# A decoder layer on eight cores: the attention steps laid out anew over the engines' slots

**Profiler page.** How to read it: one execution, slowest core, us unless ns; L and a number is a source line. 1 busy time by engine, 2 the same in 40 slices (tenths; PEclk the granted TensorE clock), 3 DMA queues, 4 the chain that set the end, 5 groups by cost and what they waited for, 6 DMA issues and landing times.

```text
span 404.1 us, 13404 instructions; the slowest of 8 cores (397.8 to 404.1 us)
## 1 busy us (share of the span) xinstructions
PE 333.4 (82%) x4815; PEld 209.1 (52%) x4815; DVE 334.4 (83%) x1123; ACT 266.5 (66%) x761; POOL 205.8 (51%) x593
## 2 busy tenths in 40 slices
PE   8699999979999999999999999999999830025674
PEld 3344555546555556555565556556587610024664
DVE  5278889976999999999989999997555489999693
ACT  3325898975999899988998899888733541013320
POOL 1112246564668777777776866867762310472200
PEclk9899999995999999999999999999975895555858
DMA  2973965598756873455335445520000200000000
GB/s 65 193 145 83 116 123 101 114 194 105 115 91 89 118 113 84 83 119 121 81 85 104 90 98 83 71 67 5 3 2 0 104 1 1 0 2 5 2 5 28
DMA packets 90041, 30.38 MB, mean 75 GB/s; under 512 B 75768, under 2 KB 89080, under 8 KB 89848
## 3 DMA queue, kind: packets, MB, share of 16 engines
q1 hardware_dynamic: 89832, 29.45, 40.7%
q10 hardware_dynamic: 144, 0.07, 0.1%
HBM read 11.94 MB, written 0.26 MB: 30 GB/s over the span
## 4 chain that ended last, share of the span: by engine, by line
PE 54%; DVE 13%; issue 13%; ACT 12%; POOL 4%; DMA 2%; SPq 1%; POOLq 0%; DVEq 0%; ACTq 0%
PE psum L1210 14%; PE psum L1159 10%; ACT qk_parts L554 5%; ACT p L608 5%; PE psum L1241 5%; PE psum L1171 4%; PE psum L1216 3%; DVE nmax L800 3%; PE psum L1272 3%; PE psum L1082 3%; PE psum L1235 2%; DMA bias_t<-in_L_attn_b_proj 2%; PE psum L1328 2%; PE psum L1254 2%; DVE top L918 1%
## 5 line engine op out<-in xcount | busy, mean ns | idle before, releaser
L800 DVE TENSOR_REDUCE nmax<-psum 128x4 f32<-128x512 f32 x256 | 171.8, 676 | 13.6 <-PE psum L1210 12.2
L608 ACT ACTIVATE p<-psum 128x512 f32<-128x512 f32 x256 | 148.1, 611 | 18.8 <-PE psum L1216 17.7
L1210 PE MATMUL psum<-k,q 32*128 32x128 bf16 x1024 | 91.5, 217 | 10.2 <-ACT p L608 4.9
L1216 PE MATMUL psum<-q,k 32*128 32x128 bf16 x1024 | 95.0, 218 | 0.6 <-ACT p L608 0.5
L1210 PEld LDWEIGHTS psum<-k,q 32*128 32x128 bf16 x1024 | 55.6, 92 | 73.5 <-issue 37.9
L1159 PE MATMUL psum<-p,vp 128*32 128x256 f32 x1024 | 70.2, 391 | 0.2 <-ACT p L608 0.2
L1216 PEld LDWEIGHTS psum<-q,k 32*128 32x128 bf16 x1024 | 56.9, 93 | 3.6 <-ACT p L608 2.0
L479 POOL TENSOR_TENSOR qk_parts<-qk_rest,qk_parts 128x128 bf16<-128x128 f32 x32 | 14.6, 455 | 71.2 <-ACT qk_parts L554 71.2
L554 ACT ACTIVATE qk_parts<-psum 128x384 bf16<-128x384 f32 x64 | 27.9, 488 | 24.5 <-PE psum L1241 21.5
L1159 PEld LDWEIGHTS psum<-p,vp 128*32 128x32 f32 x1024 | 26.9, 110 | 18.6 <-issue 0.8
L1241 PE MATMUL psum<-w_qkv,xT_all 128*128 128x384 f32 x64 | 27.3, 507 | 0.0
(11 more groups left out here) (180 smaller groups left out, 741.0 us busy)
## 6 DMA issues: line engine op xcount, KB each, us to landing
xT_all<-in_xT SPq DMA_DIRECT2D x8, 256.0 KB, 4.2
x_all<-in_x SPq DMA_DIRECT2D x8, 256.0 KB, 3.4
cT_all<-in_ctxT SPq DMA_DIRECT2D x8, 240.0 KB, 3.6
c_all<-in_ctx SPq DMA_DIRECT2D x8, 240.0 KB, 3.6
iota_t<-const_iota SPq DMA_DIRECT2D x1, 1024.0 KB, 4.6
gel<-in_L_ffn_key_in SPq DMA_DIRECT2D x4, 128.0 KB, 7.4
k<-qk_parts SPq DMA_TRANSPOSE x32, 3.3
q<-qk_parts SPq DMA_TRANSPOSE x32, 3.6
```

What stands on the lines that cost most here:

```text
L608: nc.scalar.activation(p32[:, k, :], st_bank[k % 2][:, :], ACT.Exp, scale=SCALE).then_inc(s1["exp_ok"], 1)
L800: nc.vector.tensor_reduce(nmax[b % 2][:, MC * k:MC * k + MC], s_bank[k % 2][:, :].rearrange("q (g k) -> q g k", g=MC), AX.X, ALU.max, nega ...
L1210: last_s = mm(s_bank[at % 2][:, cols], q4[scored % DEEP][rows, slot, :], k4[scored % DEEP][rows, slot, :], start=True, stop=True)
L1216: last_st = mm(st_bank[k % 2][:, cols], k4[b % DEEP][rows, slot, :], q4[b % DEEP][rows, slot, :], start=True, stop=True)
```

**Starting point.**

| | before |
|---|---|
| median of three runs | 405.03 us |
| the profiled execution's own time | 405.89 us |
| its span on the slowest core | 404.1 us |
| TensorE busy | 333.4 us (82%) |
| VectorE busy | 334.4 us (83%) |
| ScalarE busy | 266.5 us (66%) |
| GpSimd busy | 205.8 us (51%) |
| mean granted TensorE clock, core 7 | 0.890 |

**Reference program.**

```python
def attn(x):                                  # 32 batches of 128 rows, 128 columns, 16 heads, HD = 4
    q, k, v = split(x @ w_qkv.T)              # q, k: two maps of 4 columns per head; v: 8 per head
    a1 = softmax(q1 @ k1.T * HD ** -0.5) @ v  # per head
    a2 = softmax(q2 @ k2.T * HD ** -0.5) @ v
    o = a1 - lam * a2                         # the head difference
    o = rms_norm(o) * sub_norm_w * (1 - LAMBDA_INIT)
    return o @ w_proj.T + b_proj
x = layernorm(x + attn(x))                            # y1 -> x1
x = layernorm(x + softmax(x @ ctx.T) @ ctx)           # s2, p2, pv2, y2 -> x2
# feed-forward: batch norm over all rows (xstats), top-8 product keys, gelu, weighted sum, layernorm
```

**Modification.** Only the attention pipeline is changed. TensorE's weighted products (`weigh`) stood in pairs in slots 0 and 4; now one run each stands in slots 0, 2, 4 and 6, and each odd slot holds one larger product (turn back, qkv, proj, pv2 with s2). The copy of the weighted products moves from slot 5 to slot 7, and turning them back goes from slot 7 to slot 1 of the next step. The PSUM banks are regrouped: bank 0 holds qkv, s2 and pv2; bank 1 the head outputs, proj and x2T; bank 2 oT, x1T, p2T and nmT. The head difference goes from VectorE to GpSimd: GpSimd first multiplies the second map's reciprocal sums by minus lambda, VectorE scales, and GpSimd adds. The low parts and the middle parts of q and k are made apart, those of k one step later. The cross attention comes one step earlier and the pipeline has one step fewer.

```diff
-        LAST1 = 12
+        LAST1 = 11
-        qkv_ps, p2T_ps, x2T_ps = bank[0][:, 0:384], bank[0][0:S, 0:128], bank[0][:, 128:256]
+        qkv_ps, s2_ps, pv2_ps = bank[0][:, 0:384], bank[0][:, 0:S], bank[0][:, 128:256]
-        nmT_ps, proj_ps, s2_ps = bank[2][0:2 * MAPS, 0:128], bank[2][:, 128:256], bank[2][:, 256:256 + S]
-        oT_ps, x1T_ps, pv2_ps = bank[2][:, 0:128], bank[2][:, 128:256], bank[2][:, 256:384]
+        proj_ps, x2T_ps = bank[1][:, 0:128], bank[1][:, 128:256]
+        oT_ps, x1T_ps, p2T_ps, nmT_ps = bank[2][:, 0:128], bank[2][:, 128:256], bank[2][0:S, 256:384], bank[2][0:2 * MAPS, 384:512]
...
 def _(pool):
+                b = i - 1
+                    pool.wait_ge(s1["mid_ok"], 2 * b + 2)
+                    nc.gpsimd.tensor_tensor(v[:, 1, :, K_LO, :], qk_rest[b % 2][:, 1, :, :], v[:, 1, :, MID_AT, :],
+                                            ALU.subtract).then_inc(s1["lo_ok"], 1)
+                b = i - 6
+                    pool.wait_ge(s1["rs_ok"], b + 1)
+                    second = rs[:, :, :].rearrange("p (b s) g -> p s b g", s=2)[:, 1]
+                    nc.gpsimd.tensor_scalar(second, second, neg_lam[:, :], None, ALU.mult).then_inc(s1["lamrs_ok"], 1)
...  (b = i - 8: ve1, nmu1, rstd1, x1)
+                b = i - 6
+                    pool.wait_ge(s1["oa_ok"], b + 1)
+                    a = oa[b % 2][:, :, :, :].rearrange("p (b s) g e -> p s b (g e)", s=2)
+                    nc.gpsimd.tensor_tensor(od[b % 2][:, :, :], a[:, 0], a[:, 1], ALU.add).then_inc(s1["od_ok"], 1)
...
 def _(act):
+                    b = i - 1
+                    if c == 0 and live(b):
+                        copy(qk_parts[b % 2][:, 1, :, K_MID, :], ...).then_inc(s1["mid_ok"], 1)
-                    if c == 5 and live(i - 5):
+                    if c == 7 and live(i - 5):
                         weighted_values(i - 5)
...
 def _(dve):
             def head_values(b):
-                dve.wait_ge(s1["rs_ok"], b + 1)
+                dve.wait_ge(s1["lamrs_ok"], b + 1)
+                wait(dve, s1["od_ok"], b - 1)
...
-                    b = i - 6
-                    if c == 3 and live(b):
-                        dve.wait_ge(s1["oa_ok"], b + 1)
-                        nc.vector.scalar_tensor_tensor(od[b % 2][:, :, :], a[:, 1], neg_lam[:, :],
-                                                       a[:, 0], ALU.mult, ALU.add).then_inc(s1["od_ok"], 1)
...
-                    b = i - 12
-                    if c == 7 and live(b):
+                    b = i - 11
+                    if c == 6 and live(b):
                         dve.wait_ge(s1["x2T_ps"], b + 1)
-                        wait(dve, s1["p2T_ok"], upto(i - 10))
                         nc.vector.bn_stats(xstats[:, b, :], x2T_ps).then_inc(s1["xst_ok"], 1)
...
 def _(pe):
             def weigh(b, n):
                 pe.wait_ge(s1["exp_ok"], upto(b, SLOTS, 2 * n + 2))
+                if n == 0:
+                    wait(pe, s1["pvs_ok"], b)
...
-                    if c in (0, 4) and live(i - 5):
+                    if c in (0, 2, 4, 6) and live(i - 5):
                         weigh(i - 5, c // 2)
-                        weigh(i - 5, c // 2 + 1)
+                    if c == 1 and live(b):          # b = i - 6
+                        wait(pe, s1["y1_ok"], upto(i - 8))
+                        wait(pe, s1["xst_ok"], upto(i - 12))
+                        turn_back(b)
...  (c == 2: oT; c == 3: qkv; c == 4: x1T, p2T; c == 5: proj, x2T; c == 6: nmT; c == 7: pv2, s2)
```

More of the change, by code:

```diff
@@ L409, in _ @@
                 piece(i, 3, c_all, ctx_in, rows_in, s1["pv2_ps"])
-                if i == B + 11:
+                b = i - 3
+                if live(b):
+                    sp.wait_ge(s1["nmT_ok"], b + 1)
+                    sp.dma_start(q4[b % DEEP][MAXROW:128:MAXSTEP, :, :], nmT[:, :]).then_inc(max_in, 16)
+                b = i
+                if live(b):
+                    sp.wait_ge(s1["lo_ok"], 2 * b + 1)
+                    wait(sp, s1["st_ps"], SLOTS * (b - DEEP + 1))
+                    turned(q4[b % DEEP][:, :, :], 0, b, qT_in)
+                if i == B + 10:
                     sp.wait_ge(s1["oa_ok"], B)
@@ new lines, in _ @@
+                b = i - 3
+                if live(b):
+                    m = nmax[b % 2][:, :].rearrange("p (a g s) -> p g a s", g=MC, s=MC)
+                    parts = nm_parts[:, :, :, :].rearrange("p g n (a s) -> p n g a s", s=MC)
+                    pool.wait_ge(s1["s_max"], upto(b, SLOTS, SLOTS))
+                    wait(pool, s1["nmT_ps"], b)
+                    nc.gpsimd.tensor_copy(parts[:, 0], m).then_inc(s1["mxh_ok"], 1)
+                    pool.wait_ge(s1["mxh_ok"], b + 1)
+                    nc.gpsimd.tensor_tensor(parts[:, 1], m, parts[:, 0], ALU.subtract).then_inc(s1["mxl_ok"], 1)
@@ new lines, in _ @@
+                b = i - 10
+                if live(b):
+                    pool.wait_ge(s1["mv2_ok"], b + 1)
+                    nc.gpsimd.tensor_scalar(ve2[:, :], mv2[:, 1:2], EPS, 1.0, ALU.add, ALU.mult).then_inc(s1["ve2_ok"], 1)
+                    nc.gpsimd.tensor_scalar(nmu2[:, :], mv2[:, 0:1], -1.0, 0.0, ALU.mult, ALU.add).then_inc(s1["nmu2_ok"], 1)
+                    pool.wait_ge(s1["ve2_ok"], b + 1)
+                    wait(pool, s1["x2_late"], b - X2_LATE)
+                    nc.gpsimd.tensor_tensor(rstd2[:, :], ve2[:, :], neg_half[:, 0:1], ALU.pow).then_inc(s1["rstd2_ok"], 1)
+                    if b < X2_LATE:
+                        pool.wait_ge(s1["nmu2_ok"], b + 1)
+                        pool.wait_ge(s1["rstd2_ok"], b + 1)
+                        nc.gpsimd.tensor_scalar(x2_of(b), y2[:, :], nmu2[:, :], rstd2[:, :], ALU.add,
+                                                ALU.mult).then_inc(s1["x2_ok"], 1)
@@ L490, in _ @@
[L490 to L502, removed]
@@ L636, in _ @@
                         if b >= 2:
+                            act.wait_ge(qT_in[b % 2], 16 * (b // 2))
+                        copy(v[:, 0, :, Q_HI, :], by_map(qkv_ps[:, 0:D]).unsqueeze(2).to_broadcast([T, MAPS, 3, HD]))
+                    if c == 4 and live(b):
+                        if b >= 2:
                             act.wait_ge(kT_in[b % 2], 16 * (b // 2))
-                            act.wait_ge(qT_in[b % 2], 16 * (b // 2))
-                        v = qk_parts[b % 2]
-                        copy(v[:, 0, :, Q_HI, :], by_map(qkv_ps[:, 0:D]).unsqueeze(2).to_broadcast([T, MAPS, 3, HD]))
                         copy(v[:, 1, :, K_HI, :], by_map(qkv_ps[:, D:2 * D]).unsqueeze(2).to_broadcast(
@@ L643, in _ @@
                         copy(vp[b % 6][:, :, 0:E], qkv_ps[:, 2 * D:3 * D].rearrange("p (h e) -> p h e", e=E)).then_inc(s1["v_ok"], 1)
-                    if c == 5 and live(i - 5):
-                        weighted_values(i - 5)
+                    b = i - 8
+                    if c == 5 and live(b):
+                        act.wait_ge(s1["x1T_ps"], b + 1)
+                        wait(act, s1["p2T_ps"], upto(i - 9))
+                        copy(x1T[:, :], x1T_ps).then_inc(s1["x1T_ok"], 1)
@@ new lines, in _ @@
+                    b = i - 9
+                    if c == 5 and live(b):
+                        act.wait_ge(s1["p2T_ps"], b + 1)
+                        copy(p2T[:, :], p2T_ps).then_inc(s1["p2T_ok"], 1)
+                    b = i - 6
+                    if c == 5 and live(b):
+                        act.wait_ge(s1["oss_ok"], b + 1)
+                        nc.scalar.activation(lnv[:, :], oss[:, :], ACT.Ln, scale=DOWN).then_inc(s1["lnv_ok"], 1)
+                        act.wait_ge(s1["lnv_ok"], b + 1)
+                        nc.scalar.activation(guess[:, :], lnv[:, :], ACT.Exp, scale=-0.5).then_inc(s1["guess_ok"], 1)
@@ L646, in _ @@
+                    b = i - 3
+                    if c == 6 and live(b):
+                        act.wait_ge(s1["nmT_ps"], b + 1)
+                        wait(act, max_in, 16 * b)
+                        copy(nmT[:, :], nmT_ps).then_inc(s1["nmT_ok"], 1)
+                    b = i
                     if c == 6 and live(b):
                         act.wait_ge(s1["rest_ok"], b + 1)
-                        v = qk_parts[b % 2]
-                        for n, at in enumerate((Q_MID, K_MID)):
-                            last = copy(v[:, n, :, at, :], qk_rest[b % 2][:, n, :, :].unsqueeze(2).to_broadcast([T, MAPS, 2, HD]))
@@ L652, in _ @@
-                        last.then_inc(s1["mid_ok"], 1)
-                    if c == 6:
-                        for lag, ps in ((3, "nmT_ps"), (7, "oT_ps"), (9, "x1T_ps")):
-                            if live(i - lag):
-                                act.wait_ge(s1[ps], i - lag + 1)
-                        if live(i - 3):
-                            wait(act, max_in, 16 * (i - 3))
-                            copy(nmT[:, :], nmT_ps).then_inc(s1["nmT_ok"], 1)
-                        if live(i - 7):
-                            copy(oT[:, :], oT_ps).then_inc(s1["oT_ok"], 1)
```

(120 more changed lines are left out.)

230 lines of the change are left out of this document (75 added, 155 removed).

**After the run.** New time over old: 1.164, so slower.

The changed kernel takes 478.91 us, the median of five executions (468.44 to 492.58), against 405.03 us before (402.47 to 407.76). Left out of the ratio are executions in which one die ran over 1% longer at a lower clock, or which lie over 1.5% above the fastest; the others (468.44 and 472.55 us of this kernel) give 1.164, with a 95% interval of 1.156 to 1.171. That is 16% slower where 3.5% faster was forecast. The profiled execution took 478.91 us; its slowest core, core 4, has a span of 476.9 us, the others 447.6 to 473.8.

The account below looks back on a forecast made before the run. The prediction took VectorE, with ScalarE close behind, to bound the kernel. About 10 us from 22 full steps, 2 from filling and draining and 2 from the removed step took 405 to 391 us, range 382 to 400.

Parts of the forecast that it names:

- the kernel is held by VectorE, with ScalarE close behind: Attention pipeline, 100 to 250 us: of 8.11 us a batch VectorE works 7.66 and ScalarE 7.31.
- a step of 7.65 us: Forecast time per batch in the fully loaded pipeline, 0.45 us less than before; about 10 us over some 22 steps.
- The statistics no longer wait for p2T: Column statistics on VectorE read x2T from bank 1, no longer waiting for the p2T copy: up to 0.43 us a batch.
- the head difference leaves VectorE: The head difference, 342 ns of VectorE, goes to GpSimd; counted as about 0.27 us because records overlap a little.
- four evenly spaced runs would keep the other engines fed: Weighted products, evenly spaced, should keep VectorE and ScalarE fed; ScalarE had lost 8.7 us waiting for the qkv product.
- GpSimd had room: GpSimd, busy 107.4 of 150 us, can take the head difference and a small product by lambda.
- The strongest way to the other side: Handoffs through VectorE, GpSimd and ScalarE's copy stall each batch 0.7 us beyond savings: about 411 us; slower by over 1%: 0.07.
- The removed last step: End of the attention pipeline: one step fewer was to save about 2 us.

**Why the prediction was wrong.**

The main cause is that the new layout gives TensorE more work per step (8.6 us of its own where the whole step took 8.15) and makes it the limit, at the full clock and far more at the low one. Two losses follow, about equal on the slowest core, whose span went from 404.1 to 476.9 us.

**The step at the full clock: 8.15 to 8.95 us.** Over the nineteen steps from batch 12 to batch 31 this is 15 us. TensorE's products other than scores now come in eight places of a step instead of five, and by the chains they take 5.70 us instead of 5.11. Of these 0.6 us, 0.28 are the weighted products in four runs instead of two; the rest is mostly the qkv product, which stands alone (0.84 us, 0.66 behind another large product), and the transposes, which no longer stand in one burst. In the old layout the four separate runs alone left the step at 8.15 us (407.7 us in all, ratio 1.006) and the chain TensorE throughout: they filled the room that TensorE had. What came on top in the new layout lengthened the step. With the copy of the turned row maxima moved behind ScalarE's exponential of slot 7 the new step was 8.6 us, so ScalarE's leg between two steps was worth 0.3 us. With the head difference put back on VectorE as well it stayed at 8.6 us, and the chain was TensorE throughout, so the other 0.5 us is TensorE's own work. Taking work off TensorE didn't help in this layout: with the weighted products in pairs again the step was 9.1 us, and the chain went through VectorE and ScalarE.

**The low clock.** In the kernel before, the clock between 40 and 160 us was 0.96 to 1.00 of full on all cores. In the changed one it was 0.54 to 0.80: it fell to its lower level at 40 to 62 us (on one core at 17) and stayed there for 48 to 120 us, at 13 to 14 us a step. Cores of one execution give the price: core 2 had 48 us of it and started batch 31 at 294.7 us, core 4 had 106 us and started it at 313.9, so a microsecond at the low clock cost 0.33 us, and 106 of them 35 us. That is about half of the slowest core's 73. The strongest evidence is the kernel with the late copy of the row maxima, where core 0 kept its clock but for 7 us and ended at 423.8 us and core 5 lost it for 116 us and ended at 470.3, in the same execution. The rest of the 73 us is the 15 us of longer steps, some 14 us in the stretch from batch 31 to the end (149 us before, 163 on this core, about 154 on the others), and some 9 us before batch 12.

Why the clock stays low is shown only in part. What holds it there isn't gaps: TensorE was busy for 50.00 of 50 us while its clock was low. What makes it fall may be gaps: in the five microseconds before the fall TensorE was busy for 3.4 to 4.2 us on the seven cores of the changed kernel that fell after 40 us, and for 3.1 to 3.3 us on the three cores of the kernel before whose clock fell at about 90 us and came back within 10. The kernel before with its filler removed had smaller gaps (4.22 and 4.40 us busy of five) and lost nothing (404.5 us); no run gave the old layout gaps as deep at 40 to 60 us. How deep they are doesn't decide how long the clock stays low: in the new layout with the late copy one core fell after five microseconds with 4.38 us busy and stayed low for 116 us, while the kernel before fell after 3.10 and was back within 10. It isn't the division of the weighted products alone: the kernel before with its four runs apart took 407.7 us, with clocks of 0.93 to 1.00. But within the new layout the division matters: with the runs in pairs the longest low stretch was 34 us and the next 20.5 (473.8 us in all), with pairs and the late copy the longest was 27 us (455.2 us). Idle matmuls in every slot of four early steps gave 462.6. The Trainium skill describes a clock gate that follows TensorE's recent activity (TensorE: Matmul & The Clock Gate, What's actually happening). The records agree that the clock has two levels, but a TensorE whose records fill the whole time was left at the lower one for over 100 us here, so a busy engine in the profile isn't enough to foresee the clock.

Point by point:

- That the kernel is held by VectorE, with ScalarE close behind, is the step that failed. VectorE was busy for 47 of 50 us, but TensorE for 48, and the prediction never added up TensorE's work. That work was some 7.9 us a step (an estimate: 8.14 us in the old layout with its runs apart, where TensorE is the whole chain, less the 0.27 which that adds). So a step of 7.65 us was out of reach even if the new layout had cost TensorE nothing. The chain already ran mostly through TensorE (54% of the span). Taking 0.7 us a batch off VectorE left it idle 16% of the time from 200 to 250 us and shortened nothing.
- The statistics no longer wait for p2T, and the head difference leaves VectorE: both happened, and neither was on a path that mattered once TensorE was the limit.
- That four evenly spaced runs would keep the other engines fed, for 7.65 us a batch, had the wrong sign: 8.95 us. A run of eight weighted matmuls takes 0.57 us and a run of sixteen 1.00; a lone transpose 0.26 us and one in a burst 0.11.
- GpSimd had room, as forecast, and its new work cost nothing by itself: with the difference on VectorE the changed kernel's step was still 8.95 us.
- The strongest way to the other side was a stall of 0.7 us through VectorE, GpSimd and ScalarE's copy of the weighted products. It named real waits but the wrong one: VectorE waited 0.8 and 0.65 us a batch without harm, and the leg that cost 0.3 us went through the copy of the turned maxima. Its 411 us is also too small for its own terms: 0.7 us beyond what is saved, over 22 steps, would be about 416.
- The removed last step was to give 2 us. The stretch from the last qkv product to the end became about 5 us longer on seven cores; what the removal alone gave, no run shows.
- The granted clock had no term at all, and it became half of the loss. It had been 0.87 from 60 to 100 us on the slowest core before:

```profile
60.00:100.00 40.00, 37.22 (x494) 22.01 (x489) 32.96 (x81) 32.21 (x93) 22.34 (x70) 0.87 0.74 125
```

**What to carry to other kernels.**

Before moving matmuls about, add up TensorE's time by kinds of product along the chain, with the first of each run priced by its own row: here the first transpose of a run cost 0.26 us and the next 0.11. An engine busy for 48 of 50 us has little room for an order that cuts its work into more runs, whatever it saves the neighbours: here 0.28 us a step still fitted, and what came on top did not. And read the granted clock of every core and stretch: a layout whose step at the low clock is TensorE alone can lose tens of microseconds on some cores and none on others.

**What the runs showed of the hardware.**

- At the lower clock level a step of the changed layout took 14.1 us, 1.6 times its 8.95, with TensorE busy throughout (50.00 of 50 us), and this lasted up to 120 us in the profiled execution. The kernel before also fell to the lower level at about 90 us on three cores, but left it after 3 to 10 us.
- The changed kernel with one copy of ScalarE moved ranged from 451.3 to 603.5 us in six executions. In the longest, one core had a mean clock of 0.543 and took 601.6 us beside another that took 420.4 with a clock of 0.901. The kernel before stayed within 402.5 to 408.2 us beside it.
- Moving that 0.27 us copy by one slot shortened each step at the full clock by 0.3 us, yet the time didn't fall with it: the fastest execution took 451.3 us against 468.4, the median 520.7 against 478.9. A shorter step and a higher clock didn't go together.
